# A depthwise 4 x 4 blur on TensorE: prepared column sums against products over tiles of 29 rows by 4 columns

## The chip, the cores and the metric

One Trainium2 chip, one program on 8 of its cores; each core computes 64 of the 256 channels of one of the two images. The time is the device time of the slowest core in microseconds. The kernel before took 258.1, 258.77 and 258.75 us, a median of 258.75.

## What is computed

`x` is (2, 256, 128, 128) in float32. `_gn` normalizes over groups of 8 channels; in the reference, cut to what matters:

```python
def _L0_conv_ref(input, kernel):        # a 4 x 4 kernel of each channel, wrapped at the edges
    x = jnp.pad(input, ((0, 0), (0, 0), (3, 3), (3, 3)), mode='wrap')
    x = jnp.pad(x, ((0, 0), (0, 0), (2, 1), (2, 1)))
    out = conv(x, flip(kernel), feature_group_count=C)
    return out[:, :, 3:-3, 3:-3]

def _L1_conv_ref(x, w1, b1, w2, b2):
    gap = jnp.mean(x, axis=(2, 3))
    s = relu(relu(gap @ w1.T + b1) @ w2.T + b2)
    q_s = clip(floor(s), 0, 5)
    pools = [maxpool(x, k) for k in (1, 3, 5, 7, 9, 11, 13)]
    return (s - q_s) * pools[q_s + 1] + (q_s + 1 - s) * pools[q_s] + x

x = x + _L0_conv_ref(_gn(x), kernel)
x = x + _L1_conv_ref(_gn(x), w1, b1, w2, b2)
```

The blur runs along both axes. The score `s` of a channel needs the means and squares of all 32 groups of its image, also of those that other cores hold.

## The kernel before

A core holds its 64 channels as two halves of the image side by side: partition = half x 64 + channel, free dimension = 70 columns counted from the outer edge inwards, by 128 rows (`own`). The right half is mirrored, so both run the same way. The work has three stages.

**Stage one.** SP loads three things, interleaved in `FIRST_LOADS` (line 112): `own` (xt0 to xt4), the same pixels with rows on partitions, `blur_in` (xc0 to xc4, in the buffer `shared`), and `regions` of other channels' groups. DVE takes statistics of `own` (line 697), TensorE means over the group (`own_mean`). The blur multiplies, for each column, a matrix of 128 rows x 128 channels (stationary) with a circulant matrix of the taps `circ` (moving), which does the blur along the rows. Along the columns the four taps are mirrored, so columns 0 and 3 share a weight and columns 1 and 2 too: POOL adds them beforehand (`outer`, line 394, and in place, line 399; the first of the latter is DVE's, line 696), and two products do a column (lines 456, 457). If the taps are not mirrored, a branch with eight products a column takes over; it isn't taken here. Four columns are a bank of PSUM (`BANK_COLS`), 18 banks in all, a ring of 4 (`CONV_RING`). DVE adds a bank to `own` (`add_blur`, line 716), and as soon as a chunk's columns are there (`CUTS`), it takes the maximum over 3 columns and 3 rows (lines 738, 741, 753, 756): pooling at radius 1.

**Beside it** runs the work on 24 groups of other cores' channels: ScalarE packs a region (line 572), TensorE makes its pair products (line 477), ScalarE copies them (`take_pairs`) and asks for the region five groups on, POOL weights them (line 423), ScalarE sums (line 585). TensorE's order is written out by hand: `WOVEN` says after which bank of the blur pair products come. POOL first works out the weights `pair_w` (lines 408 to 416), behind its sums for the blur.

**Stage two.** DVE takes radii 2 to 6 (lines 738, 753), chunk by chunk, with two buffers in turn (`pool_odd`, and `pool_even` in the place of `blur_in`). SP stores each chunk of radii 1 to 5 to tables in HBM (line 336). The steps of the score (`work_out_score`) are taken up between the chunks behind chunk `SCORE_AFTER = (4, 4)`.

**The tail.** With the addresses known (line 839), POOL issues eight gathers from the tables (line 439), for each quarter of the columns (piece) the larger and the smaller radius, each as soon as the tables of that piece have landed and a slot is free. TensorE adds own pixels, larger, smaller and last radius with diagonal matrices (line 536, order `OUT_ORDER`), ScalarE takes ten banks out (line 641), DVE does the last 24 columns (lines 894, 899).

## Time and profile before

| | |
|---|---|
| median of 3 runs | 258.75 us (258.1 to 258.77) |
| the profiled execution | 258.1 us, for a span of 256.3 us on its slowest core |
| spans of the 8 cores | 253.6, 254.8, 253.0, 255.6, 241.5, 256.3, 255.6, 240.9 us |
| DVE busy | 215.5 us, 84% |
| POOL busy | 164.0 us, 64% |
| TensorE busy | 131.2 us, 51% |
| ScalarE busy | 78.8 us, 31% |
| moved by DMA | 62.46 MB, 244 GB/s over the span |

The rows are of core 5, the slowest, unless said otherwise. Times are from the start of its span. A timeline row gives start and duration in us, engine, line, operation, what is written and read (partitions x elements), how many instructions it holds and, in brackets, how long the engine stood idle before and what ended that. The granted clock of TensorE is 1.0 at 2.4 GHz and 0.5 at 1.2 GHz.

### The profile page before, as it was taken

The numbers are of one execution on the slowest core, as the hardware profiler recorded it, in microseconds if no ns is written. First come the engines' busy times: TensorE is split into PE (matmuls) and PEld (weight loads), VectorE is DVE, ScalarE is ACT, GpSimd is POOL, SyncE is SP. The second block draws the span as 40 slices with busy tenths as digits, with TensorE's granted clock in tenths as the row PEclk, the third lists the DMA queues.
The fourth block names the chain that finished last, engine by engine and source line by source line (L and its number), as shares of the span: only waits on it lengthen the run. The fifth ranks groups of instructions, "written<-read, shape, count | busy, mean of one in ns | idle before, by whom it ended". The sixth has DMA issues, their size and how long they took to land.

```text
span 256.3 us, 4674 instructions; the slowest of 8 cores (240.9 to 256.3 us)
## 1 busy us (share of the span) xinstructions
PE 131.2 (51%) x1914; PEld 100.2 (39%) x1914; DVE 215.5 (84%) x189; ACT 78.8 (31%) x266; POOL 164.0 (64%) x120
## 2 busy tenths in 40 slices
PE   0000808990597945475625554522006972039994
PEld 0000808990597935364624443422002430014441
DVE  0944998899999999999999999999999999912540
ACT  2000005114014654986476643452004000001332
POOL 5776899999999994379999624383006099941000
PEclk9999985997599997979795895595555899556999
DMA  5999999433307375999999999975333994199867
GB/s 132 303 328 336 330 333 325 141 120 118 164 3 281 120 269 140 277 258 281 333 317 287 318 322 314 353 287 218 120 164 113 326 283 98 10 341 422 292 256 318
DMA packets 11687, 62.46 MB, mean 244 GB/s; under 512 B 1936, under 2 KB 2064, under 8 KB 7824
## 3 DMA queue, kind: packets, MB, share of 16 engines
q1 hardware_dynamic: 7776, 39.41, 44.8%
q10 hardware_dynamic: 2736, 14.34, 19.1%
q0 software_dynamic: 1152, 8.39, 9.5%
q8 instruction: 17, 0.28, 0.4%
q14 instruction: 6, 0.05, 0.1%
HBM read 36.96 MB, written 25.17 MB: 242 GB/s over the span
## 4 chain that ended last, share of the span: by engine, by line
DVE 42%; issue 22%; DMA 16%; PE 15%; POOL 2%; SPq 1%; ACT 0%; POOLq 0%
DVE along L738 12%; DMA ring<-pool_tables,addr 9%; DVE pool_odd L753 8%; DMA own<-in_own_t 8%; DVE shared L753 6%; DVE along L741 6%; PE conv_ps L536 4%; DVE own L716 4%; PE pair_ps L536 3%; PE conv_ps L456 3%; PE conv_ps L457 2%; DVE pool_odd L756 2%; DVE own_ex L704 2%; POOL ring L439 2%; PE shift_ps L536 1%
## 5 line engine op out<-in xcount | busy, mean ns | idle before, releaser
L423 POOL TENSOR_TENSOR weighted<-pair_w,pairs 128x294 f32<-128x294 f32 x24 | 55.1, 2318 | 26.0 <-ACT pairs L580 16.0
L477 PE MATMUL pair_ps<-ring 128*32 128x98 f32 x1536 | 47.9, 283 | 35.2 <-ACT pairs L580 24.1
L477 PEld LDWEIGHTS pair_ps<-ring 128*32 128x32 f32 x1536 | 42.0, 126 | 40.3 <-ACT ring L572 30.9
L439 POOL DMA_INDIRECT ring<-pool_tables,addr x8 | 25.8, 3228 | 35.5 <-DVE addr L839 17.9
L456 PE MATMUL conv_ps<-circ,shared 128*128 128x128 f32 x140 | 31.3, 310 | 27.0 <-DVE shared L696 13.5
L456 PEld LDWEIGHTS conv_ps<-circ,shared 128*128 128x128 f32 x140 | 24.5, 219 | 28.2 <-DVE own L716 14.1
L738 DVE TENSOR_TENSOR along<-pool_odd 128x2048 f32<-128x2048 f32 (+4 forms) x15 | 33.0, 2219 | 0.1
L572 ACT ACTIVATE ring<-ring,neg_shift 128x1024 f32<-128x1024 f32 x24 | 27.9, 1162 | 15.8 <-DMA ring<-in_groups_x 15.6
L753 DVE TENSOR_TENSOR shared<-along 128x2048 f32<-128x2048 f32 (+4 forms) x15 | 31.8, 2138 | 0.0
L753 DVE TENSOR_TENSOR pool_odd<-along 128x2048 f32<-128x2048 f32 (+4 forms) x15 | 31.4, 2100 | 0.2
L457 PE MATMUL conv_ps<-circ,pool_odd 128*128 128x128 f32 x140 | 30.0, 299 | 0.0
L457 PEld LDWEIGHTS conv_ps<-circ,pool_odd 128*128 128x128 f32 x140 | 24.3, 217 | 0.0
L585 ACT ACTIVATE weighted<-weighted 128x98 f32<-128x98 f32 x72 | 19.7, 275 | 14.5 <-POOL weighted L423 14.2
L738 DVE TENSOR_TENSOR along<-shared 128x2048 f32<-128x2048 f32 (+3 forms) x10 | 21.9, 2194 | 0.0
L394 POOL TENSOR_TENSOR pool_odd<-shared 128x1920 f32<-128x1920 f32 (+2 forms) x5 | 19.9, 3981 | 2.8 <-DMA shared<-in_own_c 2.7
L399 POOL TENSOR_TENSOR shared<-shared 128x1920 f32<-128x1920 f32 (+1 forms) x4 | 19.2, 4810 | 1.6 <-DVE shared L696 1.4
L899 DVE SCALAR_TENSOR_TENSOR own<-ring,col,own 128x1024 f32<-128x1024 f32 x6 | 7.4, 1281 | 14.2 <-DMA ring<-pool_tables,addr 14.2
L641 ACT ACTIVATE own<-conv_ps,own_add 128x512 f32<-128x512 f32 x6 | 4.1, 687 | 45.6 <-PE conv_ps L536 45.6
L580 ACT COPY pairs<-pair_ps 128x98 f32<-128x98 f32 x24 | 5.5, 227 | 37.0 <-PE pair_ps L477 37.0
L741 DVE TENSOR_TENSOR along<-along,own 128x2048 f32<-128x2048 f32 (+2 forms) x5 | 15.3, 3054 | 0.2
L738 DVE TENSOR_TENSOR along<-own 128x2048 f32<-128x2048 f32 (+2 forms) x5 | 14.5, 2901 | 0.2
L585 ACT ACTIVATION_READ_ACCUMULATOR weighted<-weighted 128x1 f32 x72 | 13.5, 188 | 0.0
(146 smaller groups left out, 208.5 us busy)
## 6 DMA issues: line engine op xcount, KB each, us to landing
ring<-in_groups_x ACTq DMA_DIRECT2D x19, 737.0 KB, 10.9
pool_tables<-pool_odd SPq DMA_DIRECT2D x9, 1024.0 KB, 8.6
pool_tables<-shared SPq DMA_DIRECT2D x6, 1024.0 KB, 8.5
own<-in_own_t SPq DMA_DIRECT2D x4, 1024.0 KB, 17.1
ring<-in_groups_x SPq DMA_DIRECT2D x5, 737.0 KB, 29.8
shared<-in_own_c SPq DMA_DIRECT2D x3, 960.0 KB, 24.2
pool_tables<-pool_odd SPq DMA_DIRECT2D x3, 768.0 KB, 12.2
out<-own SPq DMA_DIRECT2D x2, 1024.0 KB, 5.7
```

The lines of the kernel that those rows point to most:

```text
L394: tt(outer[:, 1 + a:1 + b], blur_in[:, a:b], blur_in[:, a + KS - 1:b + KS - 1], ALU.add).then_inc(outer_ready, 1)
L423: tt(weighted[g % 2][:], flat_pairs, pairs[g % PAIRS][:].unsqueeze(1).to_broadcast([P, 3, NEAR]), ALU.mult).then_inc(weighted_done, 1)
L439: pool.indirect_dma_start(gather_slot(n, i), None, tables[n].rearrange("r p w (h a) -> (r p w h) a", a=1), bass.IndirectOffsetOnAxis(addr[ ...
L456: nc.tensor.matmul(dst, blur_in[:, w, :], circ[:, 1, :], start=True, stop=False)
L457: mm = nc.tensor.matmul(dst, outer[:, 1 + w, :], circ[:, 0, :], start=False, stop=True)
L477: mm = nc.tensor.matmul(dst[mine], packed[g % PACKS][:, n * PATCH:(n + 1) * PATCH], region[g % TILES][:, r:r + NR, c:c + NC], start=(turn ...
L536: return nc.tensor.matmul(out_ps[bank_no % len(out_ps)][:], circ[:, term, :], src, start=start, stop=stop)
L572: nc.scalar.activation(dst, src, ACT.Identity, bias=neg_shift[:, g:g + 1], accum_out=sums[:, 3, g:g + 1]).then_inc(pack_done, 1)
L585: ins = nc.scalar.activation(weighted[g % 2][:, s], weighted[g % 2][:, s], ACT.Identity, accum_out=sums[:, s, g:g + 1])
L738: k = stepped(tt(dst, src[:, a:b], src[:, a + 2:b + 2], ALU.max))
L741: k = stepped(tt(dst, dst, src[:, a + 1:b + 1], ALU.max))
L753: ins = tt(dst, src[:, :, 0:H], src[:, :, 2:H + 2], ALU.max)
```

## The change

- The blur no longer goes by columns with the rows as the contracted dimension. The 128 rows are cut into 5 tiles of 26 outputs (`ROW_TILES`, `OROWS`), which need 29 rows each, and the columns into tiles of 4. The host lays out 29 x 4 = 116 pixels of a tile on partitions. A product contracts over the 116 pixels and does both axes of the blur at once, for 4 columns x 26 rows; a second product adds what the next column tile gives to the last 3 columns. Each half of the partitions (64 channels) has its own matrices, since the right half is mirrored. So a bank takes 5 x 2 x 2 products of 64 stationary columns.
- The matrices `blur_mat` are laid out on the host from the taps (`lay_out_taps`) and loaded.
- POOL's and DVE's column sums, the building of `circ` on DVE, the test for mirrored taps and the branch are gone. The diagonals of the tail get a tile of their own, `diag`.
- `own` is loaded first, whole; then the matrices, samples, and xc parts (`XC_CUTS`, now in column tiles) with the regions between them. The mean of the samples comes after the own statistics on DVE, TensorE and ScalarE.
- `CUTS` has six chunks, the first two of 8 columns. `WOVEN` puts eight groups' pair products between the banks, the first after bank 4.

```diff
-XC_CUTS = [0, 12, 27, 42, 57, 73]
-CUTS = [0, 16, 32, 48, 60]
+TCOL = BANK_COLS
+TILE_COLS = -(-XCOLS // TCOL)
+ROW_TILES = 5
+OROWS = -(-H // ROW_TILES)
+IROWS = OROWS + KS - 1
+TPIX = IROWS * TCOL
+XC_CUTS = [0, 2, 5, 9, 14, 19]
+MAT_COLS = (2 * TCOL - 1) * OROWS
+CUTS = [0, 8, 16, 32, 48, 60]
-WOVEN = {5: 1, 8: 1, 11: 1, 14: 1, 16: 1, 17: 1}
+WOVEN = {4: 1, 6: 1, 8: 1, 10: 1, 12: 1, 14: 1, 16: 1, 17: 1}
-FIRST_LOADS = ["xt0", "xc0", "xt1", "xc1", "xt2", "xt3", "xc2", "xt4", "xc3", "region0", "xc4", "region1", "region2", "region3", "region4"]
+FIRST_LOADS = ["xt0", "xt1", "xt2", "xt3", "xt4"]
+THEN_LOADS = ["xc0", "xc1", "region0", "region1", "xc2", "region2", "region3", "xc3", "region4", "xc4"]
...
+        blur_mat = sb("blur_mat", [TPIX, 2, MAT_COLS])
+        diag = sb("diag", [P, 4, P])
-        shared = sb("shared", [P, XCOLS * P])
+        shared = sb("shared", [P, TILE_COLS * ROW_TILES * P])
+        blur_in = shared[0:TPIX].rearrange("p (t r m) -> p t r m", r=ROW_TILES, m=P)
...
-            for i in range(len(xc_in)):
-                pool.wait_ge(xc_in[i], 16)
-                a, b = OUTER_CUTS[i], OUTER_CUTS[i + 1]
-                tt(outer[:, 1 + a:1 + b], blur_in[:, a:b], blur_in[:, a + KS - 1:b + KS - 1], ALU.add).then_inc(outer_ready, 1)
-                if i:
-                    pool.wait_ge(outer_ready, i + 1)
-                    pool.wait_ge(inner_ready, i)
-                    tt(blur_in[:, a:b], blur_in[:, a + 1:b + 1], blur_in[:, a + 2:b + 2], ALU.add).then_inc(inner_ready, 1)
...
-                for w in cols:
-                    if paired:
-                        nc.tensor.matmul(dst, blur_in[:, w, :], circ[:, 1, :], start=True, stop=False)
-                        mm = nc.tensor.matmul(dst, outer[:, 1 + w, :], circ[:, 0, :], start=False, stop=True)
+                for i, (a, b) in enumerate(zip(XC_CUTS, XC_CUTS[1:])):
+                    if a in (n, n + 1):
+                        pe.wait_ge(xc_in[i], 16)
+                outs = min(TCOL, COLS - n * TCOL)
+                dst = conv_ps[n % CONV_RING][:].rearrange("p (w h) -> p w h", h=H)
+                for r in range(ROW_TILES):
+                    a, b = r * OROWS, min((r + 1) * OROWS, H)
+                    for ahead, first in ((0, 0), (1, 1)):
+                        for half in range(2):
+                            mine = slice(half * OWN, (half + 1) * OWN)
+                            mats = blur_mat[:, half].rearrange("p (o q) -> p o q", q=OROWS)
+                            mat = mats[:, TCOL:TCOL + outs - 1, 0:b - a] if ahead else mats[:, 0:outs, 0:b - a]
+                            mm = nc.tensor.matmul(dst[mine, first:outs, a:b], blur_in[:, n + ahead, r, mine], mat,
+                                                  start=(ahead == 0), stop=(ahead == 1))
```

SP's queue of loads, at its start. Before:

```order
L312 DMA taps<-in_taps 128x32
L313 DMA cst<-in_consts 128x900
L314 DMA ring<-in_samples 128x768
L308 DMA own<-in_own_t 128x2048
L305 DMA shared<-in_own_c 128x1536
L308 DMA own<-in_own_t 128x2048
L305 DMA shared<-in_own_c 128x1920
L308 DMA own<-in_own_t 128x2048 x2
L305 DMA shared<-in_own_c 128x1920
L308 DMA own<-in_own_t 128x768
L305 DMA shared<-in_own_c 128x1920
L310 DMA ring<-in_groups_x 128x1474
```

and now, in the changed kernel's own line numbers:

```order
L312 DMA own<-in_own_t 128x2048 x4
L312 DMA own<-in_own_t 128x768
L320 DMA blur_mat<-in_blur_mats 116x364
L321 DMA ring<-in_samples 128x768
L309 DMA shared<-in_own_c 116x1280
L309 DMA shared<-in_own_c 116x1920
L314 DMA ring<-in_groups_x 128x1474 x2
L309 DMA shared<-in_own_c 116x2560
L314 DMA ring<-in_groups_x 128x1474 x2
L309 DMA shared<-in_own_c 116x3200
L314 DMA ring<-in_groups_x 128x1474
L309 DMA shared<-in_own_c 116x3200
```

Own_t stands ahead of everything else now; the transfers of own_c and of the matrices have 116 lines.

DVE at the end of radius 4, where the score begins (`fin` is its first copy; line 738 is a maximum over columns, line 753 one over rows). Before:

```order
L738 TENSOR_TENSOR along<-pool_odd 128x6x128
L753 TENSOR_TENSOR shared<-along 128x1536
L753 TENSOR_TENSOR shared<-along 128x768
L738 TENSOR_TENSOR along<-shared 128x16x128
L790 COPY fin<-small_ps 128x120
```

and now, where 693 and 708 are those two lines:

```order
L693 TENSOR_TENSOR along<-pool_odd 128x6x128
L708 TENSOR_TENSOR shared<-along 128x1536
L745 COPY fin<-small_ps 128x120
L748 TENSOR_TENSOR st<-fin,neg_shift 128x24
L749 TENSOR_TENSOR st<-fin,st 128x24
L750 TENSOR_TENSOR fin<-fin 128x24
L752 TENSOR_TENSOR st<-fin,st 128x24
L755 RECIPROCAL st<-st 128x24
```

The score's first step stands one maximum over rows and one over columns earlier, and its second step (from line 755) follows the first with no maximum between.

POOL's gathers, with what they wait for. Before:

```order
L439 DMA ring<-pool_tables,addr 128x2048 [waits table_out1_0,table_out0_0,addr_ready]
L439 DMA ring<-pool_tables,addr 128x2048
L439 DMA ring<-pool_tables,addr 128x2048 [waits table_out1_1,table_out0_1]
L439 DMA ring<-pool_tables,addr 128x2048
L439 DMA ring<-pool_tables,addr 128x2048 [waits table_out1_2,table_out0_2]
```

and now:

```order
L431 DMA ring<-pool_tables,addr 128x2048 [waits table_out1_0,table_out0_1,table_out1_1,table_out0_0,addr_ready]
L431 DMA ring<-pool_tables,addr 128x2048
L431 DMA ring<-pool_tables,addr 128x2048 [waits table_out1_2,table_out0_2]
L431 DMA ring<-pool_tables,addr 128x2048
L431 DMA ring<-pool_tables,addr 128x2048 [waits table_out1_3,table_out0_3]
```

The first gather waits for two chunks of the last table, columns 0 to 8 and 8 to 16, where it waited for one of 16.

## Rows read from the trace of the kernel before

**Rows 1.** The page's part 4: shares of the chain that ended last, by engine.

```profile
DVE 42%; issue 22%; DMA 16%; PE 15%; POOL 2%; SPq 1%; ACT 0%; POOLq 0%
```

**Rows 2.** Timeline of DVE, 18 to 62 us: start, us, line, operation [idle before it, what ended it].

```profile
18.05 2.47 DVE L697 BATCH_NORM_STATS2 bn<-own 128x6 f32<-128x512 f32 x4 [3.38 <-DMA own<-in_own_t]
...
23.91 2.53 DVE L696 TENSOR_TENSOR shared<-shared 128x1152 f32<-128x1152 f32 x1 [3.39 <-DMA own<-in_own_t]
...
32.48 2.57 DVE L703 TENSOR_TENSOR own_dev<-own_mv,own_m 128x1 f32<-128x1 f32 x1
...
35.09 4.27 DVE L704 SCALAR_TENSOR_TENSOR own_ex<-own_dev,own_mv 128x1 f32<-128x1 f32 x1
...
40.84 2.75 DVE L708 SCALAR_TENSOR_TENSOR own_neg<-own_m,own_a 128x1 f32<-128x1 f32 x1
...
48.07 6.51 DVE L738 TENSOR_TENSOR along<-own 128x2048 f32<-128x2048 f32 x1
...
54.62 6.52 DVE L741 TENSOR_TENSOR along<-along,own 128x2048 f32<-128x2048 f32 x1
```

**Rows 3.** Timeline of POOL, its last two sums for the blur.

```profile
47.87 4.57 POOL L394 TENSOR_TENSOR pool_odd<-shared 128x2048 f32<-128x2048 f32 x1
...
52.51 6.47 POOL L399 TENSOR_TENSOR shared<-shared 128x2048 f32<-128x2048 f32 x1
```

**Rows 4.** Timeline of DVE: a later chunk, and radius 2's start.

```profile
68.84 2.29 DVE L738 TENSOR_TENSOR along<-own 128x2048 f32<-128x2048 f32 x1
...
78.65 2.71 DVE L716 SCALAR_TENSOR_TENSOR own<-conv_ps,own_r,own 128x512 f32<-128x512 f32 x4
...
109.52 5.08 DVE L738 TENSOR_TENSOR along<-pool_odd 128x2048 f32<-128x2048 f32 x2
```

**Rows 5.** Chain and timeline of PE: two products of the blur, a group's pair products.

```profile
27.29 0.43 PE conv_ps L457 x2
...
30.85 0.22 PE conv_ps L457 x2
...
48.96 1.59 PE L477 MATMUL pair_ps<-ring 128*32 128x98 f32 x64
```

**Rows 6.** DMA view: queues and issues of the whole span; 230 to 238 us.

```profile
q10 hardware_dynamic: 2736, 14.34, 19.1%
...
q0 software_dynamic: 1152, 8.39, 9.5%
...
ring<-in_groups_x ACTq DMA_DIRECT2D x19, 737.0 KB, 10.9
...
DMA packets 452, 3.24 MB, mean 406 GB/s; under 512 B 57, under 2 KB 57, under 8 KB 57
```

**Rows 7.** Timelines of core 5: the held gather on POOL, DVE's last maxima.

```profile
205.62 16.71 POOL L439 DMA_INDIRECT ring<-pool_tables,addr  x1 [8.05 <-DMA pool_tables<-pool_odd]
...
219.18 2.35 DVE L753 TENSOR_TENSOR shared<-along 128x1536 f32<-128x1536 f32 x2
```

**Rows 8.** Timeline of POOL on core 0: the same gather.

```profile
201.62 19.07 POOL L439 DMA_INDIRECT ring<-pool_tables,addr  x1 [5.69 <-DMA pool_tables<-pool_odd]
```

**Rows 9.** Timelines of core 7: its span, the same gather, DVE's last maxima.

```profile
core 7 of [0, 1, 2, 3, 4, 5, 6, 7], span 240.9 us
...
201.22 1.49 POOL L439 DMA_INDIRECT ring<-pool_tables,addr  x1 [5.52 <-DMA pool_tables<-pool_odd]
...
217.31 2.35 DVE L753 TENSOR_TENSOR shared<-along 128x1536 f32<-128x1536 f32 x2
```

**Rows 10.** Timeline, 175 to 181 us: ScalarE's last sums, DVE's first of the score.

```profile
176.17 0.19 ACT L585 ACTIVATION_READ_ACCUMULATOR weighted<-weighted 128x1 f32 x1
...
180.89 0.27 DVE L790 COPY fin<-small_ps 128x120 f32<-128x120 f32 x1
```

**Rows 11.** The chain that ended last, its part on PE: start, us, what.

```profile
228.53 3.78 PE pair_ps L536 x4
...
245.60 6.88 PE conv_ps L536 x16
```

More of the change, by code:

```diff
@@ L157, in host_constants, with build @@
     addresses = p[:, None] * (OC * H)
-    parts = [*shifts, same_group, same_channel, lag_col.reshape(P, -1), lag_row.reshape(P, -1), thresholds, addresses]
+    parts = [eye, same_group, same_channel, lag_col.reshape(P, -1), lag_row.reshape(P, -1), thresholds, addresses]
     return np.concatenate([np.asarray(a, np.float32) for a in parts], axis=1)
-def build(nc, groups_x, samples, own_t, own_c, taps_in, w1_in, w1_own_in, b1_in, w2_in, b2_in, consts, out):
+def build(nc, groups_x, samples, own_t, own_c, blur_mats, taps_in, w1_in, w1_own_in, b1_in, w2_in, b2_in, consts, out):
     ctx = ExitStack()
@@ L443, in _, with blur @@
         def _(pe):
-            def blur(n, paired):
+            def blur(n):
                 if n >= CONV_RING:
                     pe.wait_ge(blurred, n - CONV_RING + 1)
-                cols = range(n * BANK_COLS, min(COLS, (n + 1) * BANK_COLS))
-                for i, (a, b) in enumerate(zip(OUTER_CUTS, OUTER_CUTS[1:])):
-                    if paired and cols[0] < b and cols[-1] >= a:
-                        pe.wait_ge(inner_ready, i + 1)
-                for w in cols:
-                    i = w - cols[0]
-                    dst = conv_ps[n % CONV_RING][:, i * H:(i + 1) * H]
-                    if paired:
-                        nc.tensor.matmul(dst, blur_in[:, w, :], circ[:, 1, :], start=True, stop=False)
-                        mm = nc.tensor.matmul(dst, outer[:, 1 + w, :], circ[:, 0, :], start=False, stop=True)
-                        continue
-                    for half in range(2):
-                        mine = slice(half * OWN, (half + 1) * OWN)
-                        for j in range(KS):
-                            mm = nc.tensor.matmul(dst[mine], blur_in[:, w + j, mine], circ[:, KS - 1 - j if half else j, :],
-                                                  start=(j == 0), stop=(j == KS - 1))
+                for i, (a, b) in enumerate(zip(XC_CUTS, XC_CUTS[1:])):
[6 more added lines that the diff above has]
+                    for ahead, first in ((0, 0), (1, 1)):
+                        if first >= outs:
+                            continue
+                        for half in range(2):
[4 more added lines that the diff above has]
+                                                  start=(ahead == 0), stop=(ahead == 1))
                 mm.then_inc(conv_done, 1)
@@ L527, in _ @@
             pe.wait_ge(params_in, 80)
-            nc.tensor.matmul(hid_ps, row_shift[BACK], b1[:], start=True, stop=False)
+            nc.tensor.matmul(hid_ps, identity, b1[:], start=True, stop=False)
             pe.wait_ge(hid_own_ready, 1)
@@ L535, in add_weighted @@
             def add_weighted(bank_no, term, src, start=False, stop=False):
-                return nc.tensor.matmul(out_ps[bank_no % len(out_ps)][:], circ[:, term, :], src, start=start, stop=stop)
+                return nc.tensor.matmul(out_ps[bank_no % len(out_ps)][:], diag[:, term, :], src, start=start, stop=stop)
             pe.wait_ge(diag_ready, 4)
@@ L852, in work_out_score @@
                 for term, weight in ((D_OWN, S_C0), (D_GB, S_CB), (D_GS, S_CS), (D_LAST, S_LAST)):
-                    ts(circ[:, term, :], row_shift[BACK], one(weight), None, ALU.mult).then_inc(diag_ready, 1)
+                    ts(diag[:, term, :], identity, one(weight), None, ALU.mult).then_inc(diag_ready, 1)
             score_steps = work_out_score()
@@ L903, in _, with lay_out_taps @@
                         ins.then_inc(out_ready, 1)
+def lay_out_taps(kernel):
+    flipped = kernel[::-1, ::-1]
+    mats = np.zeros((IROWS, TCOL, 2, 2 * TCOL - 1, OROWS), np.float32)
+    for ahead in range(2):
+        for o in range(ahead, TCOL):
+            for c in range(TCOL):
+                j = c - o + TCOL * ahead
+                for q in range(OROWS):
+                    if 0 <= j < KS:
+                        mats[q:q + KS, c, 0, o + (TCOL - 1) * ahead, q] = flipped[:, j]
+                        mats[q:q + KS, c, 1, o + (TCOL - 1) * ahead, q] = flipped[:, KS - 1 - j]
+    return mats.reshape(TPIX, 2, MAT_COLS)
 def lay_out(x, kernel, w1, b1, w2, b2):
```

93 lines of the change are left out of this document (30 added, 63 removed).

## The prediction

> **What bounds the kernel now.** I read the chain of waits first, then the timelines of DVE, POOL and PE, then the DMA view. By engine the chain is led by DVE [rows 1]. It has three stretches. *Stage one* lasts until DVE starts radius 2 at 109.52 us [rows 4]: own statistics, blur, pooling at radius 1. *Stage two* is DVE alone, radii 2 to 6, until 219.18 + 2.35 = 221.53 us [rows 7]: 112.0 us. The *tail* is the gathers and TensorE's sums, 34.8 us to the end of the span at 256.3 us.
>
> In stage one the reader should see DVE held twice. It waits for loads: the second own chunk lets it go at 18.05 us, the third at 23.91 us [rows 2]. Then it waits for POOL: L703, a subtraction on 128x1, takes 2.57 us, L704 4.27, L708 2.75, and the first two maxima over 2048 elements 6.51 and 6.52 us, where a later one takes 2.29 [rows 2, 4]. POOL's sums for the blur end at 47.87 + 4.57 = 52.4 and 52.51 + 6.47 = 59.0 us [rows 3], and each of the two maxima ends 2.2 us after one of them. Only one of the two engines gets on at a time.
>
> In the tail the reader should see one gather of POOL. It starts at 205.62 us and takes 16.71 us, until DVE's last maximum is over at 221.5 [rows 7]; on core 0 one takes 19.07 us [rows 8]. On core 7 the same gather takes 1.49 us, and that core's span is 240.9 us, 21.2 us more than the end of its last maximum at 217.31 + 2.35 = 219.7 us [rows 9]. Which gathers are held like that is the second thing to decide here.
>
> **Part 1: what stage one no longer does.** POOL's nine sums, DVE's 2.53 us sum and 16 instructions for circ go. The five slow instructions of rows 2 lose 2.4 + 4.1 + 2.6 + 4.2 + 4.2 = 17.5 us. The 14 + 7 small instructions that build pair_w, which ran beside DVE's maxima, move to where POOL was doing the sums and DVE mostly reads one tensor. Four maxima of 2048 took 9.8 us where 4 x 2.29 is 9.2 [rows 4], so that saves under 3 us over the stage.
>
> **Part 2: TensorE.** Per bank five row tiles of 104 and 78 columns for each half. (Each product is two instructions in the trace.) A product of 128 columns is 0.43 us at the lower clock level (1.2 GHz), just after TensorE has stood idle, and 0.22 at the higher (2.4), some 4 us of products later [rows 5], so 910 columns are 1.6 us (3.1 at the lower level) if the two halves run side by side. The pair products, quarter-wide, do: 32 products of 98 columns in 1.59 us [rows 5], 3.4 times as fast as one after another. The eight products of before are 1.8 us a bank. DVE needs 12.5 us for four banks (four additions 2.71 us, four maxima from 68.84 to 78.65 us [rows 4]), so TensorE hides behind it once the data is there. If the halves ran one after the other it would be 3.2 us a bank, and the pair products on top would make TensorE the later: some 6 us more.
>
> **Part 3: the loads, and here the sign is decided.** Own_c grows from 4.78 to 5.64 MB and, together with the 0.17 MB of matrices, has 116 lines in place of 128. Each transfer of 128 lines splits evenly: 19 region loads and nothing else make the 2736 packets of their queue, 144 each, and the 8 gathers make 1152, also 144 [rows 6]. That is 16 shares of 8 lines and one closing packet. 116 lines don't go into 16 equal shares; the largest number of equal shares up to 16 is 4, of 29 lines. The trace has no transfer of other than 128 lines, so I bound it. *Wide*: all 16 engines at the rate between the two waits of rows 2, 2.01 MB in 5.86 us, 344 GB/s. *Narrow*: 4 engines. One engine moves 406/16 = 25.4 GB/s where the DMA is not shared out [rows 6], or 21.5 at the 344 GB/s of the start. I take narrow at 25.4, since every count of packets in the trace is one of equal shares, and keep wide as a rival.
> The Trainium skill, "DMA: Bandwidth & Descriptors", section "Why a DMA increments its semaphore by 16 and not by 1", states that a DMA uses the largest number of engines up to 16 that divides the outermost dimension of both sides. By that rule it is 4 engines here, and the time is the narrow one; by an even spread over 16 it would be the wide one.
>
> Landing times, narrow, by what one of the four engines has to move (order of SP's queue). Own_t is complete at 18.05 + (4.87 - 3.74)/0.344 = 21.3 us. Matrices, samples and xc0 are 0.216 MB per engine, 8.5 us: 29.8. xc1 0.223: 38.5. Two regions 0.094: 42.3. xc2 0.297: 54.0. Two regions: 57.7. xc3 0.371, and two regions that ScalarE asks for meanwhile: 76.0. Region 4, xc4 and two more regions: 96.2.
>
> Stage one from there. Bank 8 needs xc3: 76.0 + 3.1 (lower clock) + 0.7 (addition) = 79.8. Four maxima for columns 16 to 32, 9.8 (without the additions, which were made while DVE waited): 89.6. Columns 32 to 48, 12.5: 102.1. For columns 48 to 60 banks 13 to 15 need xc4: 96.2 + 3.1 + 1.6 + 1.6 (a pair product) + 1.6 + 0.7 = 104.8, and 7.4 of maxima: 112.2. Last chunk 1.2 + 5.5: **118.9 us, against 109.5: 9.4 us later.** At 21.5 GB/s an engine xc3 lands 9.9 us later, and stage one ends at 128.8. What part 1 gives is all swallowed by the wait for xc3.
>
> **Part 4: stage two.** Six chunks for five: ten instructions more, each with some 0.1 us that doesn't shrink with its size, 1.0 us. The first two steps of the score now stand back to back ahead of the last rows of radius 4, so DVE waits for ScalarE's root, 0.4 us. The sums that the score needs are on DVE at 180.89 us, 4.5 us behind ScalarE's last at 176.4 [rows 10]; they are asked for some 3 us sooner, but two more groups are done within the blur, so nothing waits. 118.9 + 112.0 + 1.4 = 232.3 us.
>
> **Part 5: the tail.** Gather 0 of before was released by its addresses, while DVE was at instructions of one tensor. Now it must also wait for the table of radius 5, columns 8 to 16: addresses come about 36 us ahead of DVE's end (two chunks of 8 and three operations over 16 columns are still to do where before they were done), that table is written 6.5 us later and lands 5 to 9 us after (my estimate), 21 to 25 us ahead of the end, in the middle of DVE's unbroken maxima. In rows 7 to 9 the gathers with 8.05 and 5.69 us of idle POOL before them were held, that with 5.52 was not. Gather 0 has over 10. I take it as held, up to DVE's end, with all gathers behind it. Then TensorE has the 8 products of piece 0 (larger, smaller) to do in the tail as well. Its 24 products follow each other there without a pause: 3.78 us for the first two, then 16 instructions, eight products, in 6.88, so 0.86 each [rows 11]. 8 x 0.86 = 6.9; the tail is 34.8 + 6.9 = 41.7 us.
>
> **The sum.** 232.3 + 41.7 = 274.0 us of span; the profiled execution took 258.1 for a span of 256.3, so 275.8. Its 258.1 is the lowest of three runs with median 258.75, so against the median I put 276.4 and say **276 us**. A difference of under 0.3% (0.8 us) can't be told from none.
>
> **Rivals.**
> *Wide loads* (faster). If the DMA spreads 116 lines over all engines, own_t lands at 21.3, xc1 at 27.3, xc2 at 35.1, xc3 at 43.8, each ahead of DVE. Statistics are ready at 24 us, bank 0 at 28, bank 2 at 33, and then DVE goes through: 34 + 4.9 + 6.3 + 12.5 + 12.5 + 9.4 + 6.7 = 86.3, 23.2 us earlier than before. With parts 4 and 5: 86.3 + 113.4 + 41.7 + 1.8 + 0.6 = **244 us**. For it: nothing in the trace shows a narrow transfer. Against it: all counts are of equal shares. It decides as soon as xc3 lands before 58 us or so. Chance 0.17.
> *Narrow loads, gather 0 gets through.* If the hold is a matter of where in DVE's instruction the gather arrives, and not of POOL's idleness, gather 0 may pass. Then gather 2 has only some 4 us of idleness before it; either it is held as now, tail 34.8, **269 us**, or all pass as on core 7, tail 21.2, **256 us**. All eight cores must be lucky, since the slowest counts; six of the eight hold theirs now. 0.07 each.
> *Narrow loads, halves one after the other* on TensorE: 276 + 6 = **282 us**, 0.08. The rate of the pair products speaks against it.
> *The forecast*: 0.61, from 268 (30 GB/s an engine, an estimate a fifth above rows 6) to 290 (21.5 GB/s, and a few us for a stall not foreseen).
>
> **Range and chances.** 254 to 290 takes in the forecast with its bounds and all rivals but the wide one; about 0.18 stays out. Faster: wide loads 0.17 and all gathers passing 0.07, together 0.24. Slower: 0.74. Same: 0.02.
>
> **What would show it.** The wait of DVE or TensorE for shared<-in_own_c, tens of us in stage one; xc3 landing near 76 us; a DMA share near 4/16 from 21 to 50 us. Radius 2 starting near 119 us. No DVE instruction on 128x1 over 0.5 us. The first gather, not the third, with a time of some 20 us. If the first stretch shows 300 GB/s and over throughout, part 3 is wrong and the time is near 244; if the first gather takes about 2 us, part 5 is.

## The result, and where the time went

The changed kernel takes 293.24 us (median of 4 runs, 292.33 to 301.39), the kernel before 258.43 beside it: a ratio of 1.133, with an interval of 1.125 to 1.142. Slower, as forecast, but by 35 us where I had said 17, and above my range of 254 to 290. Ratios here and below leave out the runs in which one die of the chip shows a lower clock and takes longer. The profiled execution took 294.14 us, with a span of 292.3 us on core 6, whose rows follow.

The shares of the chain that ended last, by engine (before: [rows 1]):

```profile
DMA 26%; DVE 25%; PE 23%; issue 10%; another core or an unknown queue 7%; SPq 7%; ACT 0%; POOLq 0%; DVEq 0%
```

DMA leads where DVE did. PE's timeline shows for what: each row with `shared<-in_own_c` at its end is a part of own_c for which TensorE stood still.

```profile
32.86 3.26 PE L454 MATMUL conv_ps<-blur_mat,shared 116*64 116x104 f32 x40 [32.86 <-DMA shared<-in_own_c]
...
45.99 7.82 PE L454 MATMUL conv_ps<-blur_mat,shared 116*64 116x104 f32 x120 [7.18 <-DMA shared<-in_own_c]
63.56 3.25 PE L454 MATMUL conv_ps<-blur_mat,shared 116*64 116x104 f32 x40 [9.75 <-DMA shared<-in_own_c]
...
90.11 3.20 PE L454 MATMUL conv_ps<-blur_mat,shared 116*64 116x104 f32 x40 [14.16 <-DMA shared<-in_own_c]
...
94.78 3.33 PE L454 MATMUL conv_ps<-blur_mat,shared 116*64 116x104 f32 x80
...
115.41 5.72 PE L454 MATMUL conv_ps<-blur_mat,shared 116*64 116x104 f32 x80 [7.27 <-DMA shared<-in_own_c]
```

The parts land at 32.9, 46.0, 63.6, 90.1 and 115.4 us. A bank (x40) is 3.25 us after a wait and 1.67 later (x80 in 3.33).

The stretches of the same time, with length, TensorE's granted clock, the share of the 16 DMA engines that was busy, and GB/s (the busy times of the compute engines are left out of this view here, by its filter):

```profile
50.00:55.00 5.00, 1.00 0.76 187
...
80.00:85.00 5.00, 0.50 0.26 106
...
95.00:100.00 5.00, 1.00 0.85 194
```

Divide GB/s by 16 times the share, and you have the mean rate of a busy engine: 106 / (16 x 0.26) = 25.5 GB/s where only the four engines of own_c are at work. Where regions move on the others as well it is 187 / (16 x 0.76) = 15.4 and 194 / (16 x 0.85) = 14.3. The DMA view of 74 to 79 us keeps the two apart. q10 is the queue of ScalarE's region loads, q1 that of SP, which carries own_c; packets, MB and share of the 16 engines' time:

```profile
q10 hardware_dynamic: 157, 0.80, 70.9%
q1 hardware_dynamic: 16, 0.20, 16.8%
```

0.80 MB in 0.709 x 16 x 5 us is 14.1 GB/s an engine for the regions, 0.20 MB in 0.168 x 16 x 5 us is 14.9 for own_c. Both are slow.

DVE's timeline, the rows that answer to [rows 2, 4, 7]:

```profile
20.06 2.47 DVE L650 BATCH_NORM_STATS2 bn<-own 128x6 f32<-128x512 f32 x4 [0.75 <-DMA own<-in_own_t]
...
36.67 0.16 DVE L655 COPY own_m<-small_ps 128x1 f32<-128x1 f32 x1 [13.51 <-PE small_ps L476]
36.86 0.16 DVE L656 TENSOR_TENSOR own_dev<-own_mv,own_m 128x1 f32<-128x1 f32 x1
37.05 0.22 DVE L657 SCALAR_TENSOR_TENSOR own_ex<-own_dev,own_mv 128x1 f32<-128x1 f32 x1
...
139.69 3.26 DVE L693 TENSOR_TENSOR along<-pool_odd 128x1024 f32<-128x1024 f32 x2
...
249.53 2.35 DVE L708 TENSOR_TENSOR shared<-along 128x1536 f32<-128x1536 f32 x2
```

The small operations that took 2.6 to 4.3 us take 0.2. They start late, at 36.67, since own_mean stands in TensorE's order behind bank 0, which waits for the matrices and xc0. Radius 2 starts at 139.69, 30.2 us later than before; stage two is 249.53 + 2.35 - 139.69 = 112.2 us, and the tail 40.4. POOL's first two gathers:

```profile
226.72 26.18 POOL L431 DMA_INDIRECT ring<-pool_tables,addr  x1 [31.12 <-DMA pool_tables<-pool_odd]
253.21 0.94 POOL L431 DMA_INDIRECT ring<-pool_tables,addr  x1 [0.30 <-issue]
```

The first is held for 26.18 us, to 1 us behind the end of DVE's last maxima.

### The profile page after: what moved, and what is told of

It is laid out like the page before. It is cut to its first block, busy times and chain, and to the rows that moved or that the text cites. A ratio compares the mean times of both kernels' runs of the same rounds, so it can differ in the third digit from the quotient of the medians.

```text
span 292.3 us, 5527 instructions; the slowest of 8 cores (280.3 to 292.3 us)
## 1 busy us (share of the span) xinstructions
PE 131.5 (45%) x2354; PEld 101.7 (35%) x2354; DVE 189.1 (65%) x183; ACT 78.7 (27%) x266; POOL 96.1 (33%) x111
## 3 DMA queue, kind: packets, MB, share of 16 engines
q1 hardware_dynamic: 8496, 40.24, 40.5%
## 4 chain that ended last, share of the span: by engine, by line
DMA 26%; DVE 25%; PE 23%; issue 10%; another core or an unknown queue 7%; SPq 7%; ACT 0%; POOLq 0%; DVEq 0%
DMA shared<-in_own_c 15%; DMA ring<-pool_tables,addr 11%; PE conv_ps L454 9%; DVE along L693 8%; DVE shared L708 8%; PE conv_ps L515 7%; DVE pool_odd L708 5%; PE pair_ps L468 4%; SPq L309 3%; PE pair_ps L515 2%; SPq L312 1%; SPq L314 1%; DMA pool_tables<-pool_odd 1%; DVE along L696 1%
## 5 line engine op out<-in xcount | busy, mean ns | idle before, releaser
L415 POOL TENSOR_TENSOR weighted<-pair_w,pairs 128x294 f32<-128x294 f32 x24 | 40.8, 1716 | 123.0 <-ACT pairs L559 61.5
L454 PE MATMUL conv_ps<-blur_mat,shared 116*64 116x104 f32 (+5 forms) x720 | 41.4, 289 | 73.1 <-DMA shared<-in_own_c 71.2
L454 PEld LDWEIGHTS conv_ps<-blur_mat,shared 116*64 116x64 f32 x720 | 39.6, 175 | 74.7 <-issue 67.1
L671 DVE SCALAR_TENSOR_TENSOR own<-conv_ps,own_r,own 128x512 f32<-128x512 f32 (+1 forms) x18 | 12.8, 732 | 45.7 <-PE conv_ps L454 45.6
L708 DVE TENSOR_TENSOR shared<-along 128x1024 f32<-128x1024 f32 (+4 forms) x18 | 33.0, 1839 | 0.0
L693 DVE TENSOR_TENSOR along<-pool_odd 128x1024 f32<-128x1024 f32 (+4 forms) x18 | 32.6, 1826 | 0.1
L708 DVE TENSOR_TENSOR pool_odd<-along 128x1024 f32<-128x1024 f32 (+5 forms) x18 | 31.6, 1763 | 0.2
L515 PE MATMUL conv_ps<-ring,diag 128*128 128x512 f32 x24 | 13.6, 728 | 30.4 <-DMA ring<-pool_tables,addr 30.4
L693 DVE TENSOR_TENSOR along<-shared 128x1024 f32<-128x1024 f32 (+4 forms) x12 | 20.5, 1712 | 0.0
L573 ACT ACTIVATE shift_ps<-own,own_neg 128x512 f32<-128x512 f32 x16 | 11.1, 691 | 2.1 <-issue 1.1
```

Of the source, the lines that this page charges most:

```text
L415: tt(weighted[g % 2][:], flat_pairs, pairs[g % PAIRS][:].unsqueeze(1).to_broadcast([P, 3, NEAR]), ALU.mult).then_inc(weighted_done, 1)
L454: mm = nc.tensor.matmul(dst[mine, first:outs, a:b], blur_in[:, n + ahead, r, mine], mat, start=(ahead == 0), stop=(ahead == 1))
L515: return nc.tensor.matmul(out_ps[bank_no % len(out_ps)][:], diag[:, term, :], src, start=start, stop=stop)
L573: nc.scalar.activation(squares, own[:, 1 + n * SQ:1 + (n + 1) * SQ], ACT.Square, bias=own_neg[:], accum_out=own_sq[:, n:n + 1]).then_inc(s ...
L671: stt(mine, conv_ps[n % CONV_RING][:, 0:(b - a) * H].rearrange("p (w h) -> p w h", h=H), own_r[:], mine, ALU.mult, ALU.add).then_inc(blurr ...
L693: k = stepped(tt(dst, src[:, a:b], src[:, a + 2:b + 2], ALU.max))
```

## The experiments

Medians of runs; there is one run each of e3, e4, e8, e10, e12, e14 and e15, and two of e2 and e5. "Before" ran beside each on the same chip, at 258.4 to 260.7 us. Theory: 116 lines move on four engines, that makes stage one late, and all else is small.

**1. 128 lines.** Own_c and the matrices are padded with lines of zeros, which no product reads.

```diff
+LINES = 128
-        blur_in = shared[0:TPIX].rearrange("p (t r m) -> p t r m", r=ROW_TILES, m=P)
+        blur_in = shared[0:LINES].rearrange("p (t r m) -> p t r m", r=ROW_TILES, m=P)
...
-    blur_mats = lay_out_taps(kernel)
+    blur_mats = pad_lines(lay_out_taps(kernel))
```

> The changed kernel with own_c and the matrices padded on the host by 12 lines of zeros to 128, products over the first 116 as before; nothing else. Shares theory (a transfer is cut into the largest number of equal shares up to 16 that its lines allow, 4 for 116 lines): all parts of own_c land ahead of DVE, the last near 51 us, radius 2 starts between 86 and 93 us, and with the first gather still held (tail near 41 us) the time is 240 to 250 us. Rival (the tile rows themselves are slow, by their length of 5 to 13 KB or because 10 to 20% more bytes are read): no gain or a small loss, 293 to 300 us, and the last part lands past 110 us as it does now.

Measured: 253.2 us, ratio 0.979 (0.970 to 0.987): some 2% faster than before, and 3 us above the 240 to 250 that I had expected. The same view of windows (rows of each experiment are of its slowest core, unless said otherwise):

```profile
22.00:30.00 8.00, 1.00 1.00 333
30.00:40.00 10.00, 1.00 1.01 329
40.00:50.00 10.00, 1.00 0.99 313
50.00:60.00 10.00, 1.00 1.00 341
```

And DVE's timeline at radius 2's start:

```profile
98.32 3.25 DVE L694 TENSOR_TENSOR along<-pool_odd 128x1024 f32<-128x1024 f32 x2
```

The bytes grew by a tenth, and 40 us are gone. TensorE waits for own_c only once, at the start. That is the cause of the loss. Radius 2 still starts 12 us later than the 86.3 of my rival with wide loads. Bank 0 is done at 28.7 us, as I had it, but the first addition starts at 32.5, since own_mean stands behind bank 0; DVE then waits 10.8 us for TensorE's banks. Some of that is no matter of data. PE's timeline has four stands of 2.4 to 3.5 us in the middle of a bank, 11.3 us in all, for which the trace shows no wait:

```profile
55.38 0.96 PE L455 MATMUL conv_ps<-blur_mat,shared 116*64 116x78 f32 x20 [2.47 <-issue]
```

In the DMA view the queue of instructions (q8) has one packet of 16 KB shortly ahead of the end of each, here in 53 to 54.5 us:

```profile
q8 instruction: 1, 0.02, 3.7%
```

I take these stands for waits for TensorE's own instructions. That is argued from the order of events, on this and the other cores; no run tried it, and how much of the 12 us it makes stays open.

**2. Other numbers of lines**, by the same edit with `LINES = 120` and `LINES = 118`.

> Padded to 120 lines, which make 15 equal shares of 8. Shares theory: nearly as with 128, last part of own_c by 55 us, time within 5 us of the run with 128 lines. Rival (only 128 lines, all partitions, go wide; anything less goes by 4 engines): as the changed kernel, 293 us.

> Padded to 118 lines, 2 x 59. Shares theory: 2 engines, each with 2.87 MB of own_c; at 21 to 26 GB/s the last part lands between 145 and 175 us and the time is 325 to 360 us. DMA share while nothing else is under way 2/16. Rival (anything less than 128 lines goes by 4 engines): as the changed kernel, 293 us, DMA share 4/16.

Measured: 120 lines 261.9 and 267.6 us, 118 lines 342.3. The windows of 120 lines:

```profile
30.00:40.00 10.00, 0.83 1.01 264
40.00:50.00 10.00, 0.83 0.98 258
```

And of 118:

```profile
22.00:30.00 8.00, 1.00 0.13 52
40.00:50.00 10.00, 1.00 0.13 54
```

118 = 2 x 59 lines use two engines (2/16 = 0.13), at 26 GB/s each; its last part landed at 162 us, as the count of shares says. 120 lines keep nearly all engines busy, yet move 258 GB/s, 16 per engine, where 128 lines move 313 to 341. It lost at least 9 us to 128 lines (261.9 against 253.2) where I had allowed 5. The number of shares holds; the rate of a share is something else.

**3. Own_c ahead of the regions**, all other things as in the changed kernel.

```diff
-THEN_LOADS = ["xc0", "xc1", "region0", "region1", "xc2", ...
+THEN_LOADS = ["xc0", "xc1", "xc2", "xc3", "xc4", "region0", ...
```

> The changed kernel with the five regions behind all of own_c in SP's queue. It asks for the rate of the four engines: 21 GB/s each over the load phase of the changed kernel, where I had put 25.4. If they are slowed by what the other twelve engines do at the same time (regions), the last part of own_c lands by 80 us (1.48 MB per engine at 25.4 GB/s behind 21.5 us). If four engines alone give only 21, near 92 us. The time itself gains little or nothing: the first pair products stand behind bank 4 in TensorE's order and now wait for a region past 80 us, so stage one ends near 134 us and the time is 283 to 293 us.

Measured: 301.1 us. The last part landed at 92.2 us, radius 2 started at 146.4, since the pair products between the banks now waited for their regions (TensorE stood 36 us for the first). Both the time and the start are above what I had expected (283 to 293 and 134 us). So own_c's order is not what to change. The landing was what I had expected if four engines gave only 21 GB/s by themselves; but regions moved during 45 to 70 us here too, so the landing could not tell. Its stretches can: from 65 to 70 us all engines are busy and move 201 GB/s, 12.6 each; from 75 to 80, with a share of 0.25, it is 105 GB/s, 26 each.

**4. The regions held back**, until all of own_c is there, with the pair products behind the last bank.

```diff
-WOVEN = {4: 1, 6: 1, 8: 1, 10: 1, 12: 1, 14: 1, 16: 1, 17: 1}
+WOVEN = {17: 8}
-THEN_LOADS = ["xc0", "xc1", "region0", "region1", "xc2", ...
+THEN_LOADS = ["xc0", "xc1", "xc2", "xc3", "xc4", "region0", ...
...
             for name in THEN_LOADS:
+                if name == "region0":
+                    sp.wait_ge(xc_in[len(xc_in) - 1], 16)
```

> The changed kernel with the region loads held back: SP asks for the first five only when the last part of own_c has landed, and the pair products of eight groups stand behind the last bank. All that the four engines carry from about 22.5 us on is own_c and the matrices, 5.81 MB over 4 engines = 1.45 MB each. Theory A (a four-engine share is good for 25.4 GB/s by itself, and the region loads on all 16 engines took the rest away, in bytes and in rate): 1.45 MB / 25.4 = 57 us, the last part lands at about 80 us (78 to 83) and radius 2 starts at 102 to 107 us. Theory B (the four engines give only about 21 GB/s over a long stretch, whatever else is moved): 69 us, the last part lands at about 91 us and radius 2 starts at 113 to 118 us. The pair products come late in this kernel, so its time may be bound by the score; it is the landing that decides.

Measured, on core 0:

```profile
40.00:50.00 10.00, 0.86 0.25 105
50.00:60.00 10.00, 0.80 0.26 108
60.00:70.00 10.00, 0.66 0.26 109
70.00:76.00 6.00, 1.00 0.23 94
76.00:80.00 4.00, 0.73 0.54 178
```

And PE's timeline, bank 13, the first that needs the last part:

```profile
76.84 8.07 PE L456 MATMUL conv_ps<-blur_mat,shared 116*64 116x104 f32 x160 [3.84 <-DMA shared<-in_own_c]
```

Four engines at 26 GB/s, without a break, and the last part there by 76.8 us: theory A. Radius 2 starts at 104.4 us, and between 104.4 and 106.9 on six of the eight cores. Core 3 starts it at 110.1, and core 5, the slowest, with 101 to 103 GB/s, at 113.1, where theory B had it. (290.3 us in all, since the other groups come late.) So the four engines can do what I gave them, and lose it while regions move.

**5. 112 and 4 lines**, a split that needs no padding, for own_c and, in the same way, for the matrices.

```diff
-                    sp.dma_start(blur_in[:, a:b], own_c[:, a:b]).then_inc(xc_in[i], 16)
+                    for lo, hi in ((0, 112), (112, TPIX)):
+                        sp.dma_start(blur_in[lo:hi, a:b], own_c[lo:hi, a:b]).then_inc(xc_in[i], 16)
```

> The changed kernel, nothing padded: each load of own_c and of the matrices is issued as two, of lines 0 to 111 and of lines 112 to 115. If a transfer is cut into as many equal shares as divide its number of lines (16 for 112 and 128, 4 for 116 and for 4), the large ones go on 16 engines and the small ones (1 line for each of four engines) cost little: the last part of own_c lands at 60 to 68 us where it landed at 115, radius 2 starts at 98 to 106 us, time 252 to 262 us. If what makes 116 lines slow is not the division but the layout of the tensor in HBM or lines that don't fill the partitions, the last part lands after 90 us and the time is over 270 us. Should the packets show about 14 instead of 26 GB/s an engine, as with 120 lines, the last part lands at 80 to 90 us and the time is 268 to 278 us.

Measured: 261.4 us, ratio 1.001 (0.993 to 1.008): a small edit takes back nearly all that the change had lost. But again:

```profile
40.00:50.00 10.00, 0.83 1.04 242
50.00:60.00 10.00, 0.83 1.01 229
```

All engines busy, at 14 to 15 GB/s each on this core.

**6. Which partitions a share lies on.** The kernel with 128 lines, each load of own_c and of the matrices issued in pieces: ((0, 64), (64, 128)) in e12, those of the diff in e14, and ((0, 64), (64, 96), (96, 128)) in e15.

```diff
+PIECES = ((32, 96), (0, 32), (96, 128))
...
+                    for lo, hi in PIECES:
+                        sp.dma_start(blur_in[lo:hi, a:b], own_c[lo:hi, a:b]).then_inc(xc_in[i], 16)
```

> The kernel with 128 lines, each load of own_c and of the matrices issued as two of 64 lines, so that every transfer has 16 equal shares of 4 lines, but a share no longer lies on the eight partitions that it has in a transfer of 128. Theory A (packets slow down when two of the 16 engines write into the same group of 8 partitions): the loads of own_c run at 13 to 16 GB/s an engine, about 240 GB/s over the core from 22 to 60 us, as with 112 and 120 lines; the last part lands at 66 to 78 us (58.7 in the kernel with 128 lines), radius 2 starts at 104 to 112 us, time 258 to 268 us. Theory B (they slow down when the shares of a transfer are unequal or an engine is left out, so that the engines fall out of step): nothing is unequal here, the rate stays above 300 GB/s, the last part lands at 57 to 62 us, time 251 to 256 us.

> The kernel with 128 lines, each load of own_c and of the matrices issued as three: lines 32 to 95, 0 to 31, 96 to 127. Beside it runs the kernel that issues lines 0 to 63, 64 to 95, 96 to 127: as many transfers of the same sizes, on other partitions. Theory A (two engines get in each other's way when they write into partitions of one port, and lines 32 to 95 lie on all ports where lines 0 to 63 lie on half of them): half of the bytes here move at the full rate, at 26 GB/s an engine, and half at 13 to 15, together some 17 to 19 GB/s an engine where the other kernel has 13 to 15. The window from 22 to 30 us, nearly all own_c, shows 250 to 280 GB/s against 205 to 230; radius 2 starts 3 to 6 us earlier than in the other kernel, at 101 to 105 us. Theory B (the number of lines decides: anything but 128 is slow, wherever it lies): no difference between the two beyond 1 us, both at 106 to 110 us. 
> As in the run before, with lines 0 to 63, 64 to 95, 96 to 127. Theory A: 13 to 15 GB/s an engine for all of own_c, 205 to 230 GB/s from 22 to 30 us, radius 2 starts at 106 to 110 us. Theory B: the same, and the same in the run before.

Measured: e12 262.4 us, e14 257.4, e15 265.1 (one run each). The windows of e14:

```profile
30.00:40.00 10.00, 1.00 1.01 307
40.00:50.00 10.00, 0.98 1.02 291
50.00:60.00 10.00, 0.68 1.02 296
```

And of e15:

```profile
30.00:40.00 10.00, 1.00 1.03 261
40.00:50.00 10.00, 0.66 1.04 253
50.00:60.00 10.00, 0.83 0.99 234
```

e12 has equal shares and is as slow as 112 lines (252 and 256 GB/s between 30 and 50 us). So unequal shares are not the cause. Between e14 and e15 only the position differs. From 22 to 30 us the eight cores of e14 move 248 to 279 GB/s, those of e15 211 to 230, and radius 2 starts at 96.1 to 102.5 us against 102.9 to 110.9. The number of lines can't explain that; the partitions can. The Trainium skill, "SBUF — State Buffer", section "Door 1: The DMA port swizzle", puts partitions 0 to 63 on 8 of 16 ports and 64 to 127 on the other 8, with p and p + 32 on the same port. If a share of 64 lines is four neighbouring lines, which I assume, lines 0 to 63 have two engines on each of eight ports, and lines 32 to 95 one on each of 16. These runs agree with it; neither the ports nor the lines of a share are seen in a trace. (Radius 2 had been expected at 101 to 105 us in e14; it came earlier.)

**7. The column sums put back.** The kernel with 128 lines, with additions on POOL behind each part of own_c that nothing uses. They write where the last chunks of the pool come later, so DVE also waits for their end (`junk_done`) ahead of the chunks from column 48 on. A first form, with sums into a buffer of their own, did not fit into SBUF.

```diff
+            for i in range(len(xc_in)):
+                pool.wait_ge(xc_in[i], 16)
+                for _ in range(3 if i else 1):
+                    after(tt(pool_odd[:, 60:70].rearrange("p w h -> p (w h)"), shared[:, 0:1280], shared[:, 0:1280], ALU.add))
```

> The kernel with 128 lines, and on POOL, behind each part of own_c, additions about as large as the column sums of the kernel before (13 of 1280 elements a partition, 16640 in all, written where the last chunk of the pool comes later). It adds work and changes no result. Theory A (part 1 of the prediction: the sums on POOL and the holds that they put on DVE cost stage one 17.5 us): radius 2 starts 10 to 18 us later than 98.3 us, time 262 to 271 us. Theory B (with the loads spread over 16 engines stage one waits for landings and for TensorE often enough that the sums fall into DVE's waits): radius 2 starts at most 4 us later, time 252 to 257 us. Small operations of DVE that took 0.2 to 0.9 us beside an idle POOL should take 1.5 to 4 us beside a sum in both cases.

Measured: 281.1 us, above both. DVE's timeline:

```profile
57.13 3.22 DVE L714 TENSOR_TENSOR pool_odd<-along 128x1024 f32<-128x1024 f32 x1
...
103.45 2.40 DVE L699 TENSOR_TENSOR along<-pool_odd 128x1024 f32<-128x1024 f32 x2
...
142.10 0.17 DVE L832 TENSOR_REDUCE own_sq_sum<-small_ps 128x1 f32<-128x16 f32 x1 [16.95 <-PE small_ps L503]
```

A maximum that takes 1.23 us takes 3.22 beside a sum, and yet radius 2 starts only 5.1 us later than in core 0 of e1 (102.5 to 103.7 us over all cores, against 94.8 to 98.3), between my two theories: in stage one a part of the sums fell into DVE's waits. The rest comes by another way. POOL's weights of the pairs are done late, ScalarE and TensorE wait for them, and DVE waits 16.95 us for a sum of squares that stands behind the pair products in TensorE's order. With that wait stage two is 21.8 us longer. What the sums cost is so a matter of what is queued behind POOL, and my 17.5 us for the kernel before, read from its slow instructions, is neither confirmed nor refuted.

**8. The held gather.** Ahead of each gather a memset on POOL (e6, 128 lines; e7, the kernel before), or a small addition of two inputs (e10).

```diff
+                    nc.gpsimd.memset(wake[:, k:k + 1], 0.0)
                     pool.indirect_dma_start(gather_slot(n, i), ...
```

> The kernel with 128 lines, and on POOL a memset of one column right ahead of each gather, behind its waits. Its first gather was issued at 184.9 us and took 26.8 us, to the end of DVE's last maximum. Theory A (the gather is held because POOL had stood idle for long before it; an instruction ahead of it takes that away): the memset is short, the first four gathers take about 1 us each, the products of the tail start when DVE's last maxima end or before, the tail falls from 40.7 to about 31 to 34 us and the time from 253 to 243 to 247 us. Theory B (it is held because DVE streams two inputs without a gap, whatever POOL did before): nothing changes by over 2 us; the memset may be held for an instruction of DVE, and the gather behind it still takes over 15 us.

> The kernel before with the same memsets. Its third gather took 16.7 us behind 8.1 us of idle time, the two ahead of it 1.2 and 2.8 us. Theory A (idle time decides): all gathers take 1 to 3 us, time 245 to 252 us. Theory B (the state of DVE's stream decides): 256 to 261 us.

> The kernel with 128 lines, and ahead of each gather on POOL an addition of two inputs of 16 elements, in the place of the memset tried before, which changed nothing. Theory A (a two-input operation of POOL takes its turn between two of DVE's, as the weightings of pairs do, and the gather behind it then goes through): the addition takes up to 2.3 us, the gather 1 to 3 us. Theory B (a gather is held as long as DVE's two-input operations follow each other without a gap, whatever went ahead of it on POOL): the first gather takes 20 us or more all the same, time 250 to 256 us.

Measured: 252.6, 260.3 (ratio to before 0.995) and 253.3 us: no gain. POOL's rows of e6:

```profile
181.59 0.10 POOL L433 MEMSET wake<- 128x1 f32 x1 [22.58 <-issue]
182.35 26.76 POOL L434 DMA_INDIRECT ring<-pool_tables,addr  x1 [0.66 <-issue]
```

And of e10:

```profile
182.66 26.52 POOL L433 TENSOR_TENSOR wake<-cst 128x16 f32<-128x16 f32 x1 [29.83 <-DMA pool_tables<-pool_odd]
209.35 2.17 POOL L434 DMA_INDIRECT ring<-pool_tables,addr  x1 [0.17 <-issue]
```

A memset goes through, a gather behind it doesn't; an addition of 16 elements is held itself, for 26.52 us. POOL's idleness right ahead of the gather is not what holds it.

**9. DVE stands still for the gathers.** POOL counts each gather that it has issued, and DVE waits for the count, close behind the landing of the tables that they need (e11, 128 lines; e13 is the kernel before with `HOLD = {(6, 0): 5}`).

```diff
+HOLD = {(5, 2): 2, (6, 0): 5}
                     pool.indirect_dma_start(gather_slot(n, i), ...
+                    nc.gpsimd.memset(wake[:, k:k + 1], 0.0).then_inc(issued, 1)
...
                     along_rows(radius, c, slots[c])
+                    if (radius, c) in HOLD:
+                        dve.wait_ge(issued, HOLD[radius, c])
```

> The kernel with 128 lines, and DVE stands still twice until POOL has issued the gathers whose tables have landed: for two gathers behind the third chunk of radius 5, for the fifth behind the first chunk of radius 6. If a gather is held by DVE's unbroken stream, each then takes about 0.95 us: DVE stands 2 to 4 us each time, 4 to 8 us in all, so its last maximum ends at 215 to 219 us instead of 210.8, but the first five gathers are out by about 201 us instead of 216.7 and TensorE begins its sums beside DVE: the tail behind the last maximum falls from 40.7 to 22 to 32 us, time 238 to 250 us. If the gather is slow for another reason, DVE stands for 20 us or more and the time is 265 us or more.

> The kernel before, and DVE stands still once, behind the first chunk of radius 6, until five gathers are issued. Its third gather was held for 16.7 us. If DVE's unbroken stream holds it, the third to fifth now take about 1 us each once DVE stands, DVE's last maximum ends 3 to 5 us later, and the tail behind it falls from 34.7 us to 20 to 28: time 244 to 253 us. If in this kernel the gathers are not what the tail waits for, the time rises by DVE's 3 to 5 us, to 260 to 264.

Measured: e11 238.65 us, ratio 0.918 (0.909 to 0.927); e13 252.0 us, ratio 0.970 (0.951 to 0.989), by which the gain may be as small as 1%. POOL's timeline of e11:

```profile
183.81 1.20 POOL L435 DMA_INDIRECT ring<-pool_tables,addr  x1 [31.21 <-DMA pool_tables<-pool_odd]
...
189.54 1.58 POOL L435 DMA_INDIRECT ring<-pool_tables,addr  x1 [3.22 <-DMA pool_tables<-pool_odd]
...
213.91 2.92 POOL L435 DMA_INDIRECT ring<-pool_tables,addr  x1 [6.37 <-issue]
```

And DVE's, with its two stands:

```profile
186.36 1.76 DVE L698 TENSOR_TENSOR along<-shared 128x1536 f32<-128x1536 f32 x1 [2.38 <-POOL wake L437]
...
204.32 2.29 DVE L698 TENSOR_TENSOR along<-pool_odd 128x2048 f32<-128x2048 f32 x1 [7.45 <-POOL wake L437]
...
216.54 2.35 DVE L713 TENSOR_TENSOR shared<-along 128x1536 f32<-128x1536 f32 x2
```

DVE gives up 2.38 + 7.45 = 9.8 us, more than the 4 to 8 expected: the fifth gather could be issued only at 203.24 us, when its tables had landed, 6.4 us into the second stand. The last maximum ends at 218.9 us where it ended at 210.7, and the tail falls from 40.7 to 237.2 - 218.9 = 18.3 us. TensorE does the sums of the first piece while DVE is still at its maxima. In the kernel before a stand of 4.0 us gives the same kind of gain, smaller: tail 24.4 for 34.8. With the trick on both (two stands there, one here, on two chips), the new blur with 128 lines is 238.65 / 252.0 = 0.947 of the old.

## Why the prediction failed

- **Part 1** (no sums on POOL) was right in what the trace shows: each of the small operations fell to 0.16 to 0.22 us. What they were worth was hidden by part 3, as said there.
- **Part 2** (TensorE hidden, halves side by side) was right: 3.25 and 1.67 us a bank, for 3.1 and 1.6; a bank with the halves one after the other would have been twice that.
- **Part 3** had the mechanism and missed a size, and this is the step that failed: "I take narrow at 25.4". Each of the four engines moved 5.81/4 MB of own_c and matrices, 0.025 of samples and ten regions' 0.047, 1.95 MB in the 95.3 us from 20.1 to 115.4: 20.5 GB/s; with the first stores to the tables, some 2 MB over 16 engines that my queue left out, about 21.7. The last part landed at 115.4 us, not 96.2 (104.5 to 113.7 on the other cores), and the third at 63.6, not 54.0. I took one rate for the whole stretch. Alone the engines do run at 25.5 to 26; beside region loads on the others they ran at 14.9, and the regions at 14.1. My lower bound, 21.5, was nearly right as a mean, by accident: it came from a stretch with wide transfers. Behind the last landing the chain was as forecast, 24.3 us for 22.7. Radius 2 started at 139.69 us for 118.9. That is the whole miss, 20.8 us, of which parts 4 and 5 gave 2.5 back.
- **Part 4** (stage two) was forecast at 113.4 us and took 112.2.
- **Part 5** (tail) was forecast at 41.7 us and took 40.4, with the first gather held to DVE's end, as said. The reason that I gave for it, POOL's idleness, fell with experiments 8 and 9: a gather after 6.37 us of idleness took 2.92 us in e11. That the criterion chose rightly here was luck.
- **The rival with wide loads** would have given 244 us; the kernel that has them took 253.2. Stage one is 12 us longer than I had it there, and parts 4 and 5 gave 2 back: the first addition comes late, and DVE waits for TensorE's banks, which I had taken as hidden (experiment 1).
- **The range** reached to 290 with the 21.5 GB/s and "a few us for a stall". It lacked a case of transfers that slow each other down. Nor was the lower bound carried through: I added the 9.9 us by which xc3 would land later, but in my own sum xc4 is the part that ends last. At 21.5 it lands at 21.3 + 74.9 x 25.4 / 21.5 = 109.8 us, 13.6 later, radius 2 starts at 132.5 and the time is 289.6, with nothing left under 290 for a stall.

The rule on shares that I cited from the Trainium skill, "DMA: Bandwidth & Descriptors", section "Why a DMA increments its semaphore by 16 and not by 1", agrees with all the counts here: 116 lines on 4 engines, 118 on 2, 120, 112, 64 and 128 on 15 or 16. The packets of SP's queue show it: six transfers with a packet for each line and a closing one for each engine make 6 x (116 + 4) here and 6 x (120 + 15) for 120 lines, and the totals of the profile's pages are 8496 and 8586, 90 apart. By the Trainium skill, "SBUF — State Buffer", section "Door 1: The DMA port swizzle", each engine serves a port of its own in a 128-partition transfer. Whether that would have priced the mixed stretches no run here shows.

## What to carry over

Count the lines of every transfer, and the partitions that they cover: padding 116 lines to 128 moved 10% more bytes and gained 40 us. When a transfer uses few engines, price it for the stretches in which the others work too, not only for those in which it is alone. And where one engine's instruction is held until another engine's stream ends, try a short stand of the latter: 9.8 us of DVE bought 22 us of tail.

## What the runs showed of the hardware

- A DMA engine moves about 26 GB/s whether one in eight or one in four of them is busy (54 and 108 GB/s for shares of 0.13 and 0.26). All 16 busy move 306 to 343 GB/s with 128 lines (stretches between 22 and 50 us, all cores), and 211 to 295 with 112, 120 or twice 64 lines.
- Transfers slow each other: in the changed kernel, from 74 to 79 us, the regions, transfers of 128 lines, ran at 14.1 GB/s an engine and own_c at 14.9. Beside stores as well it is less: 298 GB/s with all engines busy from 100 to 105 us, 18.6 each. Why twelve engines suffer for four is not settled; it was not tried apart.
The hold does not end with one instruction of DVE: in e1 a gather that began at 184.91 us took 26.78, over more than ten maxima, to the end of the stream.
- In the same stretch some gathers pass between two maxima in 1.6 to 3 us. What lets one pass and holds the next stays open: not idleness, not a memset or an addition ahead of it. That the hold ends when DVE stands is shown in two kernels: the three gathers of e11 for which DVE waited took 0.93 to 1.20 us, and in e13 the third gather, held until then, ended 0.8 us after DVE's last maximum ahead of the stand, and the next two took 0.94 us each.
